# A four-layer graph network on one core: the first norm and projection fused with the setup's fetches and scatters

## The diff under test

The first block now ends once `tile_idx` is known: the computation of `same`, `locF`, `locA` and the pieces and the transposes have left it, and the node counts, their matrix products and `tile_idx` have come into it. ACT loads the first weights there. Counting, norm, columns and projection are one block. In it POOL fetches the 98 sets of rows and, once `start_i` is made, scatters the 98 tiles of `ald` at once. DVE reads the fetched groups, computes the statistics between groups 2 to 5, and copies projected groups 0 to 6 out between the fetched groups 6 to 12; groups 7 to 13, the index arithmetic, the copies of the transposed tiles and its 36 counts follow behind `start_i`. ACT does 28 counts first, then norms all 14 groups (before: 7) and copies the turned ones, then does its other 48 counts; each count now waits for the one before it. `ex4`, `ex1` and `whole_rows[0]` are still filled beside the fetches, at the start of the block; `whole_rows[1]` and `rec_d` are filled in the first attention's main block, the first by one DMA, the second by 37 DMAs of 442 KB, one a step.

```diff
...
-                sp.wait_ge(dve_c.sem, dve_c.after(2))
-                sp.dma_start(eb_i_d, st6[0:G, 4 * P:5 * P].bitcast(I32)).then_inc(stores.sem, 16)
...
+            @block.scalar
+            def _(act):
+                act.wait_ge(dve_b.sem, dve_b.after(5))
+                act.dma_start(first_W, t["L0_gnn_W1"]).then_inc(weights_in.sem, 16)
+                for n, name in enumerate(("L0_gnn_a_src1", "L0_gnn_a_dst1")):
+                    for h in range(HEADS):
+                        act.dma_start(first_A[h * HID:(h + 1) * HID, n * HEADS + h:n * HEADS + h + 1],
+                                      t[name][h, :].rearrange("(n a) -> n a", a=1)).then_inc(weights_in.sem, 16)
...
-                v.memset(F[:, 0:4 * ROW], 0.0).then_inc(dve_a.sem, 1)
...
+                v.tensor_scalar(ident[:, :], iota_row[:, :], pcol[:, 0:1], None, ALU.is_equal)
+                v.memset(F[:, 0:4 * ROW], 0.0)
                 v.wait_ge(loads.sem, loads.after(16 * 5))
...
-                link(v.tensor_copy(dstF, dstI))
...
                 pe.wait_ge(dve_a.sem, dve_a.after(2))
                 for g in range(G):
                     last = pe.matmul(PS[:, 0:NT], lo_hot[:, g], hi_hot[:, g], start=g == 0, stop=g == G - 1)
                 last.then_inc(pe_b.sem, 1)
...
+        def attention(heads, table, ald_table, ex, whole_rows, next_columns=None, fills=None):
...
+            FILLS = KT // FILL
+            ZW = 396
+            empty, blank = wk[:, 6 * GW - FILL * RW:], wk[:, 6 * GW - FILL * RW - ZW:6 * GW - FILL * RW]
...
+                        if fills is not None and n == 0:
+                            sp.wait_ge(dve_a.sem, dve_a.after(1))
+                            sp.dma_start(fills[0][0:WIN, :].rearrange("(p i) d -> p (i d)", p=P).rearrange("p (m c) -> p m c", c=ZW),
+                                         blank.unsqueeze(1).broadcast_to([P, 32, ZW])).then_inc(late_zero.sem, 16)
+                        if fills is not None and 1 <= n <= FILLS:
+                            sp.dma_start(fills[1].rearrange("(p m j) w -> p m (j w)", p=P, m=FILLS)[:, n - 1], empty).then_inc(late_zero.sem, 16)
+                    if fills is not None:
+                        sp.wait_ge(late_zero.sem, late_zero.after(16 * (1 + FILLS)))
...
+                    if fills is not None:
+                        v.memset(blank, 0.0)
+                        linker(v)(v.memset(empty, 0.0))
+                        v.memset(empty.rearrange("p (j w) -> p j w", w=RW)[:, :, RW - 1:RW], -1.0).then_inc(dve_a.sem, 1)
...
-        layer_norm(xs, hs)
+        FIRST_COUNTS, ON_ACT = 28, 76
...
+            @block.gpsimd
+            def _(pool):
+                for c in range(NT):
+                    if c % GRP == 0 and c >= 2 * GRP:
+                        pool.wait_ge(rows_read.sem, rows_read.after(c // GRP - 1))
+                    pool.indirect_dma_start(rows[:, c % (2 * GRP) * P:(c % (2 * GRP) + 1) * P], None, dst_d,
+                                            bass.IndirectOffsetOnAxis(tile_idx[:, c:c + 1], 0)).then_inc(half_in[c // GRP % 2].sem, 16)
+                pool.wait_ge(starts_ready.sem, starts_ready.after(1))
+                pool.wait_ge(ex_zero.sem, ex_zero.after(32))
+                for i in range(NT):
+                    n = min(P, N + 1 - i * P)
+                    if i % GRP == 0:
+                        pool.wait_ge(dve_b.sem, dve_b.after(i // GRP + 1))
+                    pool.indirect_dma_start(ex4, bass.IndirectOffsetOnAxis(start_i[0:n, i:i + 1], 0),
+                                            ald[0:n, i * HEADS:(i + 1) * HEADS], None).then_inc(spread.sem, 16)
+                pool.wait_ge(spread.sem, spread.after(16 * NT))
+
+            @block.sync
+            def _(sp):
+                sp.dma_start(eb_i_d, heads_T[0:G, :]).then_inc(stores.sem, 16)
+                sp.dma_start(whole_rows[0][0:WIN, :].rearrange("(p i) d -> p (i d)", p=P).rearrange("p (m c) -> p m c", m=2),
+                             F[:, 0:WIN // 2].unsqueeze(1).broadcast_to([P, 2, WIN // 2])).then_inc(late_zero.sem, 16)
+                sp.wait_ge(stores.sem, stores.after(16))
+                sp.dma_start(ebi[0:1, :], eb_i_d.rearrange("(a g) p -> a (g p)", a=1)).then_inc(tables_zero.sem, 16)
+                for q in range(NG):
+                    sp.wait_ge(dve_p.sem, dve_p.after(q + 1))
+                    sp.dma_start(tab_g1[q * GW:(q + 1) * GW, :].rearrange("(i p) f -> p i f", p=P), in_made(q % 2))\
+                        .then_inc(half_out[q % 2].sem, 16)
...
+                sp.wait_ge(sent_back.sem, sent_back.after(G))
+                sp.dma_start(loc_d, loc_plain).then_inc(tables_zero.sem, 16)
+                sp.dma_start(dstT_d, dstT).then_inc(tables_zero.sem, 16)
...
+            @block.scalar
+            def _(act):
+                act.dma_start(ex4.rearrange("(p j) h -> p (j h)", p=P), F[:, 0:ROW * HEADS]).then_inc(ex_zero.sem, 16)
+                act.dma_start(ex1.rearrange("(p j) h -> p (j h)", p=P), F[:, 0:ROW]).then_inc(ex_zero.sem, 16)
+                act.dma_start(attr_d[E:EP, :].rearrange("(a b) d -> a (b d)", a=4), F[0:4, 0:(EP - E) * 4]).then_inc(tables_zero.sem, 16)
+                act.dma_start(tab_b[NP:WIN, :], F[:, 0:D]).then_inc(tables_zero.sem, 16)
+
+                def count_below(b, junk):
+
+                    act.wait_ge(counted.sem, counted.after(b))
+                    act.activation(junk, srcF, ACT.Sign, scale=-1.0, bias=bounds[:, b:b + 1],
+                                   accum_out=below[:, 1 + b:2 + b]).then_inc(counted.sem, 1)
+
+                act.wait_ge(own_counts.sem, own_counts.after(1))
+                for b in range(FIRST_COUNTS):
+                    count_below(b, fslot(5))
+                act.wait_ge(dve_s.sem, dve_s.after(NT + 1))
+                act.activation(rstd[:, :], rstd[:, :], ACT.Sqrt).then_inc(act_b.sem, 1)
...
+                norm(0)
+                for q in range(NG):
+                    if q + 1 < NG:
+                        norm(q + 1)
+                    act.wait_ge(pe_a.sem, pe_a.after(q + 1))
+                    act.wait_ge(pe_b.sem, pe_b.after(q - 1))
+                    act.copy(turned_x[q % 2], psT).then_inc(act_a.sem, 1)
+                act.wait_ge(pe_a.sem, pe_a.after(NG))
+                for b in range(FIRST_COUNTS, ON_ACT):
+                    if b == 52:
+                        act.wait_ge(dve_c.sem, dve_c.after(2))
+                        act.activation(shifted[4][0:NT, :], shifted[4][0:NT, :], ACT.Sqrt).then_inc(act_b.sem, 1)
+                    count_below(b, hslot(0))
...
-        attention_columns(W[0], W[1], W[2][:, 0:2 * HEADS], W[3][:, 0:2 * HEADS], HEADS)
-        project(W[0], tab_g1, al=W[3][:, 0:2 * HEADS], heads=HEADS, ald_table=ald_rows, ex=ex4)
...
+                def gathered_rows(q):
+
+                    v.wait_ge(half_in[q % 2].sem, half_in[q % 2].after((q // 2 + 1) * (16 * GRP)))
+                    for c in range(q * GRP, (q + 1) * GRP):
+                        link(v.tensor_scalar(few, rows[:, c % (2 * GRP) * P:(c % (2 * GRP) + 1) * P], nodeid[:, c:c + 1], 0.0,
+                                             ALU.is_lt, ALU.add, accum_out=cnt2[:, c:c + 1]))
...
+                def made_group(q):
+
+                    b = q % 2
+                    v.wait_ge(pe_b.sem, pe_b.after(q + 1))
+                    v.wait_ge(half_out[b].sem, half_out[b].after(q // 2 * 16))
+                    v.tensor_copy(in_made(b)[:, :, 0:D], group(psM[b]))
+                    both = PS[:, 3072 + b * 512:3072 + b * 512 + GRP * 2 * HEADS].rearrange("p (i h) -> p i h", h=2 * HEADS)
+                    v.tensor_copy(in_made(b)[:, :, D:], both[:, :, 0:HEADS]).then_inc(dve_p.sem, 1)
+                    v.tensor_copy(ald[:, q * GRP * HEADS:(q + 1) * GRP * HEADS].rearrange("p (i h) -> p i h", h=HEADS), both[:, :, HEADS:])\
+                        .then_inc(dve_b.sem, 1)
...
+                for q in range(3):
+                    gathered_rows(q)
+                v.wait_ge(x_in.sem, x_in.after(32))
+                stats(0, 33)
+                gathered_rows(3)
+                stats(33, 66)
+                gathered_rows(4)
+                stats(66, NT)
+                gathered_rows(5)
...
+                done = 0
+                for q in range(6, NG):
+                    gathered_rows(q)
+                    if q < NG - 1:
+                        made_group(done)
+                        done += 1
+                link(v.scalar_tensor_tensor(cnt2, cnt, float(P), cnt2, ALU.mult, ALU.add))
+                v.tensor_copy(start_i[:, :], cnt2).then_inc(starts_ready.sem, 1)
+                v.memset(shifted[0], 0.0)
+                for q in range(done, NG):
+                    made_group(q)
...
+                v.wait_ge(counted.sem, counted.after(FIRST_COUNTS))
...
+                for n, b in enumerate(own):
...
```

(52 more changed lines are left out.)

363 lines of the change are left out of this document (195 added, 168 removed).

## The program it belongs to

```python
h = jnp.maximum(_layernorm(x, axis=-1), 0.0)
# layer 0, a graph attention of 4 heads
h = (x @ W).reshape(n, heads, out_dim)
al_s = jnp.einsum('nhd,hd->nh', h, a_src)
al_d = jnp.einsum('nhd,hd->nh', h, a_dst)
e = jax.nn.leaky_relu(al_s[src] + al_d[dst], SLOPE)
# softmax of e over the edges of one destination, then
out = jax.ops.segment_sum(h[src] * w[:, :, None], dst, num_segments=n)
```

## Baseline

| | |
|---|---|
| time, median of 3 runs | 16008.82 us (16006.38 to 16009.31) |
| time of the profiled execution | 15988.96 us |
| its span, first to last instruction | 15987.2 us |
| granted clock of PE, mean | 0.615 of full speed |
| POOL busy | 11491.2 us (72%) |
| PE busy | 7535.3 us (47%) |
| DVE busy | 6588.0 us (41%) |
| ACT busy | 1597.3 us (10%) |
| instructions | 135,995 |

### Profiler output for the unedited kernel

How to read it: one execution, slowest core, us unless ns; L and a number is a source line. 1 busy time by engine, 2 the same in 40 slices (tenths; PEclk the granted TensorE clock), 3 DMA queues, 4 the chain that set the end, 5 groups by cost and what they waited for, 6 DMA issues and landing times. The chain is left out here.

```text
span 15987.2 us, 135995 instructions
## 1 busy us (share of the span) xinstructions
PE 7535.3 (47%) x37264; PEld 5950.1 (37%) x37264; DVE 6588.0 (41%) x14436; ACT 1597.3 (10%) x3978; POOL 11491.2 (72%) x12099
## 2 busy tenths in 40 slices
PE   1233333333334444327777755555555555355555
PEld 1222323222222222117777743333343333234444
DVE  5555553555555433335555542222232222422222
ACT  4000000000001100003333320000000000100000
POOL 4777775777775777777777757777667777477776
PEclk6566666566665555559999975555555555555555
DMA  4322222222222111124444442222122222122222
GB/s 148 79 63 63 63 63 65 53 54 54 54 54 39 21 31 31 28 35 107 107 107 107 107 82 53 53 53 68 49 62 53 53 53 53 49 53 53 53 53 64
DMA packets 1250939, 995.98 MB, mean 62 GB/s; under 512 B 700347, under 2 KB 1071336, under 8 KB 1248126
## 3 DMA queue, kind: packets, MB, share of 16 engines
q0 software_dynamic: 386880, 691.09, 18.3%
q1 hardware_dynamic: 640806, 272.90, 6.6%
q10 hardware_dynamic: 222520, 23.31, 1.1%
HBM read 867.45 MB, written 132.36 MB: 63 GB/s over the span
## 5 line engine op out<-in xcount | busy, mean ns | idle before, releaser
L828 POOL DMA_INDIRECT wk<-tab,srcT x4983 | 4701.7, 944 | 1694.9 <-issue 1517.3
L852 PE MATMUL PS<-wk 128*128 128x128 f32 x9966 | 2566.5, 438 | 2920.3 <-DMA wk<-tab,srcT 2920.3
L927 POOL DMA_INDIRECT hs<-tab_g,srcT x3322 | 3145.6, 947 | 1019.5 <-issue 1000.8
L852 PEld LDWEIGHTS PS<-wk 128*128 128x128 f32 x9966 | 2201.1, 325 | 3545.5 <-DMA wk<-tab,srcT 3543.9
L881 DVE TENSOR_TENSOR F<-F,PS 128x512 f32 x1248 | 859.2, 688 | 4607.0 <-PE PS L852 4607.0
L1861 POOL DMA_INDIRECT wk<-tab,hs x1776 | 1677.7, 945 | 579.0 <-issue 537.8
L1783 POOL DMA_INDIRECT rec_d<-hs x1661 | 1608.3, 968 | 540.5 <-issue 505.3
L1070 PE MATMUL PS<-wk,hs 128*128 128x128 f32 x6656 | 1266.5, 368 | 688.3 <-DVE hs L1099 658.8
L1070 PEld LDWEIGHTS PS<-wk,hs 128*128 128x128 f32 x6656 | 1180.8, 275 | 776.1 <-issue 723.4
L1114 DVE TENSOR_TENSOR F<-F,PS 128x126 f32 x3328 | 951.9, 286 | 662.6 <-ACT hs L1013 185.9
L1770 PE MATMUL PS<-hs 128*128 128x448 bf16 x416 | 224.5, 540 | 1282.0 <-DVE hs L1654 1282.0
(11 more groups left out here) (399 smaller groups left out, 9778.6 us busy)
## 6 DMA issues: line engine op xcount, KB each, us to landing
hs<-tab_b SPq DMA_DIRECT2D x1776, 56.0 KB
wk<-tab,srcT POOLq DMA_INDIRECT x4983, 2.5
hs<-tab_g,srcT POOLq DMA_INDIRECT x3322
wk<-tab,hs POOLq DMA_INDIRECT x1776
rec_d<-hs POOLq DMA_INDIRECT x1661, 2.1
rec_d<-F SPq DMA_DIRECT2D x1, 15984.0 KB, 49.0
hs<-rec_d SPq DMA_DIRECT2D x444, 36.0 KB
hs<-attr_d ACTq DMA_DIRECT2D x208, 64.0 KB
```

The source lines that it names most:

```text
L828: pool.indirect_dma_start(gbuf[g % 4 * QUAD + u], None, table, bass.IndirectOffsetOnAxis(srcT[:, edges_of(k)], 0))\
L852: last = pe.matmul(to, rows[u], onehot[j], start=False, stop=u == tiles_of(g) - 1, skip_group_check=True)
L927: pool.indirect_dma_start(gt[n % 2][:, j, :], None, table, bass.IndirectOffsetOnAxis(srcT[:, n * BT + j:n * BT + j + 1], 0)).then_inc(half ...
```

## Measured

The edit saved 0.57% of the run time.

The changed kernel takes 15916.47 us, median of 5 runs (15914.96 to 15917.78), against 16007.33 us (16004.24 to 16009.31) for the kernel before: 90.9 us less, ratio 0.9943 with a 95% interval of 0.9933 to 0.9954. The forecast was 15916. The profiled execution has a span of 15914.7 us.

The account below looks back on a forecast made before the run. POOL was taken to bound the kernel. An earlier start (19.0 us), minus 4.6 more stalls, plus 82.3 of the gap, minus 4 for slowed scatters, gave about 93 us: 16008.8 to 15916, range 15888 to 15946.

Parts of the forecast that it names:

- DVE from `start_i` on: Beside the scatters: DVE's remaining work takes 126 to 135 us, hidden behind POOL's 139.4 by 4 to 13 us.
- First block: Before the fetches: SP's issue of `x` until 36.61 us ends it; first fetch at 37.6 us, 19.0 earlier.
- the signs that I had named: Profile checks, among them first fetch at 37 to 39 us; wrong if SP is held beyond 36.6 us in the first block.
- Fetches: POOL's 98 fetches: 122 us plus 13 us of stalls, bounds 5 and 25; last one issued at 172.6.
- two to three turns of the ring: Early fetches: a 33 us flood of fills spans these turns of the two-group fetch buffer, each costing some 3 us.
- The gap: Between fetches and scatters on POOL: 87.7 us shrink to 5.4, as norm, weights and seven projected groups move beside the fetches.
- Scatters: POOL's 98 scatters: 124.7 us, plus 4 (bounds 0 and 9) for DVE operations with two inputs in SBUF.
- the row of the scans: Profile before: 8 DVE scans with two SBUF inputs slowed POOL's fetches by 0.4 us per us; basis for 4 us.
- DVE ends the block: Rival, fused block: DVE or ACT ends it 5 to 15 us late, 15921 to 15931 us; chance 0.15.
- Flood holds the fetches: Rival, fetches: groups land only after the fills and `x`, POOL loses 30 us more, 15946 us; chance 0.05.
- Counts hold POOL: Rival, scatters: DVE's 36 counts hold POOL as the scans did, 29 us, 15945 us; chance 0.02.
- Fills slow the attention: Rival, attention: 37 fill pieces delay POOL, gain gone at 1.8 us each, 16041 and more from 2.4; chance 0.05.

Follow-up runs that it names:

- more_on_dve: The changed kernel with 52 counts on DVE instead of 36 and 60 on ACT instead of 76; one profile, the attention's first fetch 24 us later.
- fills_twice: The changed kernel with every fill of the first attention's main block made twice, the second into unread tables; 15901.13 us against 15992.75 for the kernel before.
- x_in_second: The changed kernel with the two loads of `x` moved from the first block to the fused one, behind `ebi`; 15917.00 us, 88.2 less than the kernel before.
- fill_behind: The changed kernel with the fill of `whole_rows[0]` moved behind the stores of the projected groups; 15904.68 us against 16005.23 for the kernel before.
- fills_in_setup: The changed kernel with `whole_rows[1]` and `rec_d` filled behind `ebi` in the fused block, none in the attention; 15912.67 us against 15994.04 for the kernel before.
- both_moved: The changed kernel with both the `whole_rows[0]` fill behind the groups' stores and `x`'s loads in the fused block; 15898.96 us, 106.3 less than the kernel before.
- all_moved: both_moved with the fills of `ex4` and `ex1` also moved behind ACT's first 28 counts; 15885.17 us against 15994.04 for the kernel before.
- norm_behind: The changed kernel with DVE's statistics and all copied-out groups behind `start_i`; one profile, 15952.83 us, the attention's first fetch 50.9 us later.
- before_again: The kernel before, unchanged, profiled once more; 16008.49 us, span 16006.7.

## Afterwards

### Why the prediction was right, point by point

| step | forecast | measured |
|---|---|---|
| first fetch | 37.6 us | 40.15 |
| last fetch issued | 172.6 | 174.58 |
| stalls in the fetches | 13 | 12.4 (134.43 less 98 x 1.245) |
| first scatter | 178 | 180.98 |
| scatters | 124.7 + 4 | 128.9 |
| behind the last one | 10.7 | 10.96 |
| DVE from `start_i` on | 126 to 135 | 123.4 here, some 131 in more_on_dve |
| fills in the attention | 0 | 0 (fills_twice) |
| gain | 93 | 89.4 at the attention's start, 90.9 by the medians |

Against the profile before, the start gave 16.5 us (forecast 19.0), the stalls took 3.9 (4.6), the gap gave 81.3 (82.3), the scatters took 4.2 (4) and the wait behind them 0.2 (0): 89.4 (93). The sum holds part by part. That the time came out at 15916.47 against 15916 is luck all the same: the gain was 2 us off, and the kernel before measured 1.5 us less over five runs than over the first three.

- *First block*: the mechanism was right, which x_in_second shows (27.43 without the load). The size was off by 2.6 us, because SP came to the long issue later, 16.55 instead of 14.24, and was held as long as before, 22.34 us, so until 38.89. Two of the signs that I had named say the same: the first fetch was not at 37 to 39 us, and SP was held longer than 36.6 us, by which this step was wrong, in its size. All the other signs came as forecast.
- *Fetches*: the sum of the stalls was right by luck, and its make-up wrong. I had taken two to three turns of the ring at some 3 us each for the fills, and had put part of the 13 us on DVE's order, statistics and first copied group; it was one stall, and fill_behind, where it is gone with `ex4` and `ex1` still in their place, shows that all of it was the fill of `whole_rows[0]`. DVE's order cost nothing in these two, but it does elsewhere: in fills_in_setup (2.73 us), both_moved (2.46) and all_moved (2.63) the first copied group, for which DVE waits 8.0 to 10.2 us for PE, holds the fetched groups and so POOL.
- *The gap*: right, and shown from the other side by norm_behind. Of the gain, some 10 us belong to the fills that left the fetches (fills_in_setup), and 51 to the work that stands beside the fetches (norm_behind); these are single changes, and no run shows that they add up.
- *Scatters*: the 4 us were right, and the row of the scans was the better guide than the inference of the Trainium skill ("SBUF — State Buffer", "Who interferes with whom"). The condition I named, two inputs in SBUF, was only part of it.
- *DVE ends the block*: it didn't, by 16 us, and my sum of DVE's work was some 3 us too high even for a fast PE; more_on_dve and norm_behind, where DVE does end the block, show that this is the next bound.
- *Flood holds the fetches*: by one stall of 11.9 us, not by 30 more than I took. *Counts hold POOL*: 0.97 us a scatter beside all 36. *Fills slow the attention*: excluded with twice the fills.
- The profiled execution was not near 15896, as I had written, but at 15916.47. The 20 us between the first profile and the runs belonged to that one execution and its quicker fetches, as before_again shows, and not to the kernel. The gain in us could be carried over from the profile to the runs even so, since the quick pace was the same over the whole execution.

### What to carry to other kernels

Where one engine's issues are the bound, look for its gaps, and put the work that fills them beside its own stretches; then price what that work does to the issuing engine, here 0.3 to 0.4 us per us of large DVE operations from SBUF, and nothing for counts that write their sum out. Look where a bulk fill starts: here one beside the first of a chain of small fetches cost 11.6 us, and moving its issue down the list was worth 9.4, while 23 MB of further fills in a stretch that fetches a step ahead cost nothing. A load moved off the critical path must also not be late where it is used: x_in_second gained 12.7 us at its start and lost them behind it, since SP's issue of `x` took 50.6 us there, and the same edit was worth 6.8 us (311.47 to 304.70) once the fill ahead of `x` had been moved too.

### What the runs showed of the hardware

A DVE operation of 1664 columns from one SBUF input held POOL's scatters about as much as one with two inputs (2.3 us for 5.3 us of work, 3.1 for 9.6). SP was held in issuing one load of 12,416 rows of 512 bytes for 22.3 to 24.5 us without a fill beside it, 33.4 us beside the fills of `ex4` and `ex1` and 50.6 us beside these and `whole_rows[0]`. The time between the last scatter of 4-value rows and POOL's first fetch of the next block was 10.95 us with a wait for the landing and 9.56 without. POOL's fetches took 944 ns in the mean of one execution and 945 in that of another, and this one part in a thousand is 16 us of the whole kernel's time.
